# Waiting for a group's gathers and scatters in GpSimd's first loop of a graph-network kernel's node pass

## The chip, the cores and the metric

The kernel runs on one core of one Trainium2 chip. The metric is the device time of one execution in microseconds (us). Before the change the median of three runs is 6162.47 us (6162.44 to 6163.67). The engines are called PE (TensorE), DVE (VectorE), ACT (ScalarE), POOL (GpSimd) and SP (SyncE).

## The reference

A graph of 100,000 nodes with 128 channels and 50,000 edges, sorted by destination, goes through a pre-norm GAT block of three layers and then a pre-norm message-passing block of three layers:

```python
edge_index = jnp.stack([src, dst])
h = jnp.maximum(_layernorm(x, axis=-1), 0.0)
x = x + _L0_gnn_ref(h, edge_index, Ws, att_src, att_dst, bias)      # 3 x: x = x + sigmoid(gat_conv(x))
h = jnp.maximum(_layernorm(x, axis=-1), 0.0)
x = x + _L1_gnn_ref(edge_index, h, edge_weight, We0, ..., bn2)      # 3 x: edge MLP, segment_sum, node MLP
```

Most nodes are the destination of no edge. For these the whole network needs no neighbour, and the kernel computes it in one sweep over all nodes. The nodes that have edges are computed again, with their neighbours, in the later passes, one row ("slot") per edge.

## The kernel before, in words

The program has phases that follow one another, each ended by `end_phase`, which is a barrier of all five engines: a setup, the **node pass** (lines 545 to 905), an edge pass (`edges_pass`), three GAT passes (`gat_pass`) and three passes of the second network (`net_pass`). An edge group is P * U = 128 * 4 = 512 edges; there are GE = 98 groups.

In the node pass two jobs that don't depend on each other run side by side.

- SP, PE, ACT and DVE compute the sweep over all nodes: 196 groups of 512 nodes are loaded by SP, normed, multiplied and turned, and seven results of each group are stored by SP (L597). The order on each engine is written out by lags (`unrolled`).
- POOL issues DMAs alone (`@block.gpsimd`, from L611). Its **first loop** takes each edge group through `load_records` (L619 loads the group's records `p_es`, 16 KB), `gather_x` (L629: four indirect DMAs fetch 128 rows of `x` each into `p_rows`; L634: four indirect DMAs scatter the records into `node_map`, the table from a node to its slot) and `store_x` (L644 stores `p_rows` to `raw_rows`, 256 KB). Its **second loop** can begin when all scatters have landed (the waits on `p_mp` behind the first loop). For each group it loads the source indices (L652, `p_gi`), looks them up in `node_map` by four indirect DMAs (L662, `p_lk`) and stores the answers (L670, `lookups`). At its end POOL waits for the stores and comes to the barrier. The edge pass loads `raw_rows` (SP, L953) and gathers by source.

`pipeline` sets the order in both loops: with stages at lags 0, 1 and 2, step s issues stage 0 of group s, stage 1 of group s-1 and stage 2 of group s-2. The first steps and the last ones are written out and the middle is a `Fori` loop of UX = 4 steps, since each group uses one of four buffers (slots). A semaphore of a slot counts 16 for each DMA, so 64 for four: `p_gx` (printed as p_gathered) counts gathers, `p_mp` (p_mapped) scatters, `p_rs` (p_rows_stored) stores, `p_es` (p_records) record loads. `settle` is a semaphore increment between two waits.

Of the kernel before, what the change touches and what calls it, by code (L numbers as in the profile page):

```python
# [10 lines left out]
U = 4  # L11
GE = -(-E // (P * U))
# [34 lines left out]
UX = 4  # L47
# [36 lines left out]
def pipeline(eng, groups, work, un, base=0):  # L84


    low = min(lag for lag, _ in work)
    work = [(lag - low, fn) for lag, fn in work]
    depth = max(lag for lag, _ in work)
    first = depth + un  # L90
    turns = (groups - first) // un

    def step(s, i):
        for lag, fn in work:
            g = s - lag
            if i is not None or 0 <= g < groups:
                fn(Turn(i, g + base, un, base))

    for s in range(first):
        step(s, None)  # L100
    with eng.Fori(0, turns) as i:
        for k in range(un):
            step(first + k, i)
    for s in range(first + turns * un, groups + depth):
        step(s, None)
# [18 lines left out]
def after_dma(eng, sem, g, each=16, since=0):  # L124

    if g.i is not None or g.c - since >= g.un:
        eng.wait_ge(sem, g.uses(0, each, since))
# [30 lines left out]
def build(nc, x, edges, edge_w, dst_rows, src_lookups, bnd_rows, bnd_cols, bnd_numbers, slot_numbers, node_numbers,  # L158
# [8 lines left out]
    def dram(name, shape, dt=f32):  # L167
        return nc.dram_tensor(name, shape, dt, kind="Internal").ap()
# [4 lines left out]
    raw_rows = dram("raw_rows", [EP, C])  # L173
# [15 lines left out]
    with ExitStack() as ctx:  # L189
        def sb(name, shape, dt=f32, c=None):  # L190
            return (c or ctx).enter_context(nc.sbuf_tensor(name, shape, dt))
# [16 lines left out]
        def settle(eng):  # L208

            if eng.engine not in settled:  # L210
                settled[eng.engine] = nc.alloc_semaphore(name=f"settled_{len(settled)}")
            eng.sem_inc(settled[eng.engine], 1)

        def sems(name, n=4):
            return [sem(f"{name}{k}") for k in range(n)]
# [307 lines left out]
        def slot_rows(t, g):  # L523
            return t[ds(g.at(P * U), P * U), :].rearrange("(p u) c -> p u c", p=P)
# [7 lines left out]
        p_es, p_gx, p_mp, p_rs = (sems(f"p_{k}", UX) for k in ("records", "gathered", "mapped", "rows_stored"))  # L532
        p_gi, p_lk, p_ls = (sems(f"p_{k}", UX) for k in ("src_loaded", "looked_up", "lookups_stored"))
        with ExitStack() as c2:
# [17 lines left out]
            edge_rows = [sb(f"p_rows{k}", [P, U, C], f32, c2) for k in range(UX)]  # L552
# [30 lines left out]
            with nc.Block() as block:  # L583
# [27 lines left out]
                @block.gpsimd  # L611
                def _(q):
                    def load_records(g):
                        b = g.slot
                        after_dma(q, p_gx[b], g, 16 * U)
                        settle(q)
                        after_dma(q, p_mp[b], g, 16 * U)
                        settle(q)
                        q.dma_start(es[b][:, :, :], records[ds(g.at(1), 1), :, :].rearrange("a p w -> (a p) w"))\  # L619
                         .then_inc(p_es[b], 16)  # L620

                    def gather_x(g):
                        b = g.slot
                        q.wait_ge(p_es[b], g.uses())
                        settle(q)
                        after_dma(q, p_rs[b], g)
                        settle(q)
                        for u in range(U):
                            q.indirect_dma_start(  # L629
                                out=edge_rows[b][:, u, :], out_offset=None, in_=x,  # L630
                                in_offset=bass.IndirectOffsetOnAxis(
                                    ap=es[b][:, u, DSTI:DSTI + 1].bitcast(i32), axis=0)).then_inc(p_gx[b], 16)
                        for u in range(U):
                            q.indirect_dma_start(  # L634
                                out=node_map, out_offset=bass.IndirectOffsetOnAxis(
                                    ap=es[b][:, u, OUTL:OUTL + 1].bitcast(i32), axis=0),
                                in_=es[b][:, u, :].bitcast(i32), in_offset=None,
                                bounds_check=N - 1, oob_is_err=False).then_inc(p_mp[b], 16)

                    def store_x(g):  # L640
                        b = g.slot
                        q.wait_ge(p_gx[b], g.uses(1, 16 * U))
                        settle(q)
                        q.dma_start(slot_rows(raw_rows, g), edge_rows[b][:, :, :]).then_inc(p_rs[b], 16)  # L644
                    pipeline(q, GE, [(0, load_records), (1, gather_x), (2, store_x)], UX)
                    for k in range(UX):
                        q.wait_ge(p_mp[k], 16 * U * ((GE - k + UX - 1) // UX))

                    def load_src(g):
                        after_dma(q, p_lk[g.slot], g, 16 * U)  # L650
                        settle(q)
                        q.dma_start(gi[g.slot][:, :], src_lookups[ds(g.at(1), 1), :, :].rearrange(  # L652
                            "a p u -> (a p) u")).then_inc(p_gi[g.slot], 16)

                    def look_up(g):
                        b = g.slot
                        q.wait_ge(p_gi[b], g.uses())
                        settle(q)
                        after_dma(q, p_ls[b], g)
                        settle(q)  # L660
                        for u in range(U):
                            q.indirect_dma_start(  # L662
                                out=lk[b][:, u, :], out_offset=None, in_=node_map,
                                in_offset=bass.IndirectOffsetOnAxis(ap=gi[b][:, u:u + 1], axis=0)).then_inc(p_lk[b], 16)

                    def store_lookups(g):
                        b = g.slot
                        q.wait_ge(p_lk[b], g.uses(1, 16 * U))
                        settle(q)
                        q.dma_start(lookups[ds(g.at(1), 1), :, :, :].rearrange("a p u w -> (a p) u w"),  # L670
                                    lk[b][:, :, :]).then_inc(p_ls[b], 16)
                    pipeline(q, GE, [(0, load_src), (1, look_up), (2, store_lookups)], UX)
                    for k in range(UX):
                        q.wait_ge(p_rs[k], 16 * ((GE - k + UX - 1) // UX))
                        q.wait_ge(p_ls[k], 16 * ((GE - k + UX - 1) // UX))
# [109 lines left out]
                def _(v):  # L785
# [50 lines left out]
                    def newton(g):  # L836
                        if not closes(g):
                            return
                        _, s = tiles_of(g.c // MG)
                        step(V.tensor_tensor(s[0], s[2], s[2], ALU.mult))  # L840
                        seen()
                        step(V.scalar_tensor_tensor(out=s[0], in0=s[0], scalar=-0.5, in1=s[1], op0=ALU.mult, op1=ALU.mult))
                        seen()
                        step(V.scalar_tensor_tensor(out=s[2], in0=s[0], scalar=1.5, in1=s[2], op0=ALU.add, op1=ALU.mult))
                        seen()

                    def shifts(g):
                        if not closes(g):
                            return
                        _, s = tiles_of(g.c // MG)  # L850
                        V.scalar_tensor_tensor(out=s[3], in0=s[3], scalar=-0.5, in1=s[2], op0=ALU.mult, op1=ALU.mult)\
                         .then_inc(shifted, 1)
# [82 lines left out]
        def edges_pass(first_rows, first_gathered):  # L935
# [6 lines left out]
            with ExitStack() as c2:  # L942
# [5 lines left out]
                with nc.Block() as block:  # L948
# [23 lines left out]
                    def _(v):  # L972
# [36 lines left out]
                        def newton(g):  # L1009
                            if g not in ends:  # L1010
                                return
                            _, (a_, b_, y_, f_) = tiles_of(g)
                            norm(V.tensor_tensor(a_, y_, y_, ALU.mult))
                            norm_seen()
                            norm(V.scalar_tensor_tensor(out=a_, in0=a_, scalar=-0.5, in1=b_, op0=ALU.mult, op1=ALU.mult))
                            norm_seen()
                            norm(V.scalar_tensor_tensor(out=y_, in0=a_, scalar=1.5, in1=y_, op0=ALU.add, op1=ALU.mult))
                            norm_seen()
# [1007 lines left out]
```

## Time and profile before

| what | value |
|---|---|
| median of three runs | 6162.47 us |
| the profiled execution's own time | 6175.46 us |
| its span, first to last instruction | 6173.8 us |
| DMAs issued by POOL's first loop | 98 record loads, 392 gathers, 392 scatters, 98 stores |
| DMAs issued by POOL's second loop | 98 index loads, 392 lookups, 98 stores |
| first DMA of POOL's first loop | 63.30 us |
| first DMA of POOL's second loop | 1219.64 us |
| last DMA of POOL's second loop | 1866.27 us |
| first DMA of the edge pass (SP) | 1896.26 us |

All times in rows count from the span's start. In a row of the timeline the first number is the start, the second the duration, and the brackets give the idle time of the engine ahead of it and what ended it. On POOL, a DMA instruction counts as busy while its descriptors are written; the transfer itself runs on the DMA engines afterwards. "issue" in brackets is time in which the engine waited for nothing that the profile shows.

### The profile page before, as it was taken

How to read it: one execution, taken by the hardware profiler on the slowest of the kernel's cores; microseconds unless marked ns; L12 is line 12 of the kernel's file. 1: busy time of each engine (PE TensorE's matmuls, PEld its weight loads, DVE VectorE, ACT ScalarE, POOL GpSimd, SP SyncE). 2: the span in 40 equal slices, each digit the busy share in tenths (PEclk: the TensorE clock that was granted, in tenths of full speed). 3: DMA queues.
4: the chain of work that ended last, by engine and by line, in shares of the span. 5: the costliest groups of instructions: out<-in, count | busy, mean ns of one | idle time of the engine just before them, and what ended most of it. 6: DMA issues, size and time to landing. Idle time of an engine off the chain costs nothing. (4 is left out here: it accounts for less than half of the span.)

```text
span 6173.8 us, 105530 instructions
## 1 busy us (share of the span) xinstructions
PE 4999.9 (81%) x23702; PEld 3000.7 (49%) x23702; DVE 4397.4 (71%) x11923; ACT 3474.3 (56%) x7591; POOL 4265.2 (69%) x4317
## 2 busy tenths in 40 slices
PE   4999999999984678747783777799999997766665
PEld 2666666666651144424442444466656663333332
DVE  7888898888865799858885999656545544444443
ACT  3888888888865766636662666533323323333332
POOL 4777777777775237557756765377677757777777
PEclk9999999999997978968886888899999999999998
DMA  6888888888766666647664887677677764444442
GB/s 199 279 284 292 285 287 291 284 248 245 226 178 207 206 183 202 201 123 204 200 196 139 257 262 261 203 215 222 207 223 236 236 201 140 132 128 125 125 127 88
DMA packets 873056, 1288.61 MB, mean 209 GB/s; under 512 B 290838, under 2 KB 343799, under 8 KB 866139
## 3 DMA queue, kind: packets, MB, share of 16 engines
q1 hardware_dynamic: 729954, 1051.71, 50.9%
q0 software_dynamic: 142688, 232.29, 16.6%
q8 instruction: 148, 2.42, 0.2%
q14 instruction: 266, 2.18, 0.1%
HBM read 634.34 MB, written 654.88 MB: 209 GB/s over the span
## 5 line engine op out<-in xcount | busy, mean ns | idle before, releaser
L1771 POOL DMA_INDIRECT n_xs<-table,n_gi x1176 | 1210.2, 1029 | 569.5 <-issue 343.4
L1477 POOL DMA_INDIRECT g_xs<-table,g_gi x1048 | 1078.0, 1029 | 683.7 <-issue 306.8
L1914 DVE TENSOR_TENSOR_SCAN n_dT<-n_km,n_dT,bank 128x512 f32<-128x512 uint8 x291 | 372.3, 1280 | 1014.1 <-PE bank L1799 983.6
L1874 ACT ACTIVATE n_eT<-bank,edge_b 128x512 f32<-128x512 f32 x294 | 202.2, 688 | 802.3 <-PE bank L1816 802.3
L694 PE MATMUL bank<-n_xT,gat_w 128*128 128x512 f32 (+1 forms) x1176 | 544.2, 599 | 15.5 <-ACT n_xT L755 13.2
L713 PE MATMUL bank<-n_zT,wn 128*128 128x512 f32 (+1 forms) x1176 | 538.5, 594 | 6.6 <-ACT n_zT L755 6.6
L1782 POOL DMA_INDIRECT out_dram<-n_xn,n_eo x392 | 434.2, 1108 | 124.5 <-issue 115.4
L634 POOL DMA_INDIRECT node_map<-p_es x392 | 408.2, 1041 | 119.5 <-issue 113.1
L662 POOL DMA_INDIRECT p_lk<-node_map,p_gi x392 | 393.2, 1003 | 126.3 <-issue 109.5
L629 POOL DMA_INDIRECT p_rows<-in_x_dram,p_es x392 | 386.0, 985 | 124.8 <-issue 112.6
L1590 ACT ACTIVATE g_xw<-g_xs,g_cols 128x128 f32<-128x128 f32 x1176 | 371.0, 387 | 89.0 <-DVE g_cols L1279 52.9
L886 DVE COPY n_ro<-bank 128x512 f32<-128x512 f32 (+1 forms) x392 | 256.5, 685 | 202.4 <-PE bank L723 161.1
L1288 DVE CUSTOM_DVE_ANT_0 g_junk<-g_xs,v_src 128x128 f32<-128x128 f32 x1176 | 271.6, 283 | 171.6 <-DMA g_xs<-table,g_gi 170.8
L1554 PE MATMUL bank<-gat_w,g_acc 128*128 128x128 f32 x2352 | 391.8, 317 | 0.0
L1927 DVE TENSOR_TENSOR_SCAN n_aT<-n_km,n_aT,n_mT 128x512 f32<-128x512 uint8 x291 | 374.0, 1285 | 22.6 <-DVE n_mT L1921 15.0
L859 DVE TENSOR_TENSOR n_xT<-n_xT,n_sg 128x512 f32<-128x512 f32 (+1 forms) x588 | 369.6, 683 | 7.9 <-ACT n_sg L763 3.5
L774 ACT ACTIVATE n_zT<-bank,node_b 128x512 f32<-128x512 f32 (+1 forms) x588 | 359.4, 674 | 22.9 <-PE bank L713 22.3
L1307 DVE TENSOR_TENSOR_SCAN g_acc<-g_gb,g_acc,bank 128x512 f32<-128x512 f32 x291 | 367.3, 1262 | 2.0 <-PE bank L1544 1.8
L1554 PEld LDWEIGHTS bank<-gat_w,g_acc 128*128 128x128 f32 x2352 | 329.4, 217 | 76.0 <-issue 76.0
L763 ACT ACTIVATE n_sg<-bank,gat_b 128x512 f32<-128x512 f32 (+1 forms) x588 | 358.7, 675 | 5.7 <-PE bank L694 5.5
L723 PEld LDWEIGHTS bank<-ident,n_zT 128*128 128x128 f32 (+1 forms) x2352 | 271.1, 142 | 160.1 <-issue 158.2
L723 PE MATMUL bank<-ident,n_zT 128*128 128x128 f32 (+1 forms) x2352 | 309.3, 277 | 37.7 <-DVE n_ro L886 13.3
(274 smaller groups left out, 12217.2 us busy)
## 6 DMA issues: line engine op xcount, KB each, us to landing
table<-n_ro SPq DMA_DIRECT2D x768, 256.0 KB
g_gb<-decays SPq DMA_DIRECT2D x294, 256.0 KB
n_xd<-table SPq DMA_DIRECT2D x294, 256.0 KB
table<-g_xn SPq DMA_DIRECT2D x196, 256.0 KB
g_xo<-table SPq DMA_DIRECT2D x196, 256.0 KB
edge_feats<-n_eT SPq DMA_DIRECT2D x196, 256.0 KB
table<-n_xn SPq DMA_DIRECT2D x196, 256.0 KB
n_ea<-edge_feats SPq DMA_DIRECT2D x196, 256.0 KB
```

Of the source, the lines that this page charges most:

```text
L629: q.indirect_dma_start(out=edge_rows[b][:, u, :], out_offset=None, in_=x, in_offset=bass.IndirectOffsetOnAxis(ap=es[b][:, u, DSTI:DSTI + 1 ...
L634: q.indirect_dma_start(out=node_map, out_offset=bass.IndirectOffsetOnAxis(ap=es[b][:, u, OUTL:OUTL + 1].bitcast(i32), axis=0), in_=es[b][: ...
L662: q.indirect_dma_start(out=lk[b][:, u, :], out_offset=None, in_=node_map, in_offset=bass.IndirectOffsetOnAxis(ap=gi[b][:, u:u + 1], axis=0 ...
L694: T.matmul(banks[2 + m][:, :, 0:p], lhsT=gat_w[:, m, :], rhs=xT[m][g][:, :, 0:p], start=True, stop=True).then_inc(d_mm[m], 1)
L713: T.matmul(banks[2 + m][:, :, 0:p], lhsT=wn[m][:, 0, :], rhs=zT[m][g][:, :, 0:p], start=True, stop=True).then_inc(c_mm[m], 1)
L723: last = T.transpose(banks[5 + m][0:p, k, :], zT[m + 1][g][:, k, 0:p], ident[:, :])
L1477: q.indirect_dma_start(out=xs[g % XR][:, u, :], out_offset=None, in_=tables[l], in_offset=bass.IndirectOffsetOnAxis(ap=gi[(g - G0) % 6][:, ...
L1554: last = T.matmul(to[:, u, :], lhsT=acc[g % 3][:, u * P:(u + 1) * P], rhs=gat_w[:, l, :], start=False, stop=True, skip_group_check=True)
L1771: q.indirect_dma_start(out=xs[g][:, u, :], out_offset=None, in_=tables[L], in_offset=bass.IndirectOffsetOnAxis(ap=gi[g][:, u, slot_word:sl ...
L1782: q.indirect_dma_start(out=out, out_offset=bass.IndirectOffsetOnAxis(ap=eo[g][:, u, OUTF:OUTF + 1].bitcast(i32), axis=0), in_=xn[g][:, u, ...
L1914: V.tensor_tensor_scan(in_order(dT[g][:, :]), kept(g), in_order(flat_banks[1]), 0.0 if begins(g) else carry(dT[g.before(1)]), ALU.mult, AL ...
L1927: V.tensor_tensor_scan(in_order(aT[g][:, :]), kept(g), in_order(mT[g][:, :]), 0.0 if begins(g) else carry(aT[g.before(1)]), ALU.mult, ALU. ...
```

## The change

`store_x` is gone as a stage of its own. Its wait for the four gathers and its store are now in `gather_x`, between the gathers and the scatters, and behind the scatters the same function waits for them to land. The pipeline has two stages, at lags 0 and 1. The DMAs are the same in number and size.

```diff
                                     ap=es[b][:, u, DSTI:DSTI + 1].bitcast(i32), axis=0)).then_inc(p_gx[b], 16)
+                        q.wait_ge(p_gx[b], g.uses(1, 16 * U))
+                        settle(q)
+                        q.dma_start(slot_rows(raw_rows, g), edge_rows[b][:, :, :]).then_inc(p_rs[b], 16)
                         for u in range(U):
                             q.indirect_dma_start(
                                 out=node_map, out_offset=bass.IndirectOffsetOnAxis(
                                     ap=es[b][:, u, OUTL:OUTL + 1].bitcast(i32), axis=0),
                                 in_=es[b][:, u, :].bitcast(i32), in_offset=None,
                                 bounds_check=N - 1, oob_is_err=False).then_inc(p_mp[b], 16)
-
-                    def store_x(g):
-                        b = g.slot
-                        q.wait_ge(p_gx[b], g.uses(1, 16 * U))
+                        q.wait_ge(p_mp[b], g.uses(1, 16 * U))
                         settle(q)
-                        q.dma_start(slot_rows(raw_rows, g), edge_rows[b][:, :, :]).then_inc(p_rs[b], 16)
-                    pipeline(q, GE, [(0, load_records), (1, gather_x), (2, store_x)], UX)
+                    pipeline(q, GE, [(0, load_records), (1, gather_x)], UX)
```

One group on POOL inside the first loop's repeated body, before the change (slots are the digits behind the names; a wait in brackets is on semaphores and stands ahead of the instruction):

```order
L629 DMA p_rows2<-in_x_dram,p_es2 128x128 [waits p_records2,p_rows_stored2]
L629 DMA p_rows2<-in_x_dram,p_es2 128x128 x3
L634 DMA node_map<-p_es2 100000x8 x4
L644 ISA [waits p_gathered1]
L644 DMA raw_rows<-p_rows1 128x512
L619 ISA [waits p_gathered0,p_mapped0]
L619 DMA p_es0<-records 128x32
```

The same place on POOL after the change (the lines below L629 have moved by a few):

```order
L629 DMA p_rows1<-in_x_dram,p_es1 128x128 [waits p_records1,p_rows_stored1]
L629 DMA p_rows1<-in_x_dram,p_es1 128x128 x3
L635 ISA [waits p_gathered1]
L635 DMA raw_rows<-p_rows1 128x512
L637 DMA node_map<-p_es1 100000x8 x4
L619 ISA [waits p_mapped1,p_gathered3,p_mapped3]
L619 DMA p_es3<-records 128x32
```

Before, the store behind the gathers of slot 2 is that of slot 1, and its wait is for gathers that were issued one group earlier; the wait on p_mapped ahead of a load is for scatters of two groups earlier. Now the store waits for the gathers issued just ahead of it, and the next load for the scatters issued just ahead of it. The records of the next group are still loaded one group ahead.

The end of the first loop on POOL, before:

```order
L629 DMA p_rows1<-in_x_dram,p_es1 128x128 [waits p_records1,p_rows_stored1]
L629 DMA p_rows1<-in_x_dram,p_es1 128x128 x3
L634 DMA node_map<-p_es1 100000x8 x4
L644 DMA raw_rows<-p_rows0 128x512 [waits p_gathered0]
L644 DMA raw_rows<-p_rows1 128x512 [waits p_gathered1]
L652 DMA p_gi0<-in_src_lookups_dram 128x4 [waits p_mapped3,p_mapped2,p_mapped0,p_mapped1]
```

and after:

```order
L629 DMA p_rows1<-in_x_dram,p_es1 128x128 [waits p_mapped0,p_records1,p_rows_stored1]
L629 DMA p_rows1<-in_x_dram,p_es1 128x128 x3
L635 DMA raw_rows<-p_rows1 128x512 [waits p_gathered1]
L637 DMA node_map<-p_es1 100000x8 x4
L651 DMA p_gi0<-in_src_lookups_dram 128x4 [waits p_mapped1,p_mapped3,p_mapped2,p_mapped0]
```

Both versions wait for the last scatters ahead of the second loop; the last two stores, which stood together at the end, now stand each within its group.

## Rows read from the trace of the kernel before

**Rows 1.** The page: the span, and busy time of each engine.

```profile
span 6173.8 us, 105530 instructions
PE 4999.9 (81%) x23702; PEld 3000.7 (49%) x23702; DVE 4397.4 (71%) x11923; ACT 3474.3 (56%) x7591; POOL 4265.2 (69%) x4317
```

**Rows 2.** Stretches: length, busy us of each engine, granted clock, DMA share, GB/s.

```profile
63.30:1219.64 1156.34, 1124.19 (x5595) 725.64 (x5596) 1023.31 (x2876) 997.80 (x2071) 909.03 (x981) 1.00 0.86 282
1219.64:1866.87 647.23, 606.82 (x3026) 394.99 (x3024) 518.20 (x1409) 518.47 (x1068) 507.10 (x588) 0.97 0.75 220
1866.87:1896.26 29.39, 1.07 (x4) 0.68 (x4) 1.38 (x2) 0.00 (x0) 0.00 (x0) 0.50 0.12 48
```

**Rows 3.** POOL's waits, 60 to 1220 us: total, times, longest.

```profile
POOL node_map L634 <- issue: 113.1, 371, 0.3
POOL p_rows L629 <- issue: 112.6, 370, 0.3
```

**Rows 4.** Groups of POOL's instructions, 60 to 1217 us: busy us, mean ns, idle before.

```profile
L634 POOL DMA_INDIRECT node_map<-p_es x392 | 408.2, 1041 | 119.5 <-issue 113.1 <-DMA p_rows<-in_x_dram,p_es 5.5 <-DMA p_es<-records 0.9
L629 POOL DMA_INDIRECT p_rows<-in_x_dram,p_es x392 | 386.0, 985 | 124.8 <-issue 112.6 <-DMA p_es<-records 9.4 <-DMA p_rows<-in_x_dram,p_es 2.7
L644 POOL DMA_DIRECT2D raw_rows<-p_rows x98 | 58.9, 601 | 0.0
L619 POOL DMA_DIRECT2D p_es<-records x98 | 58.0, 592 | 56.9 <-POOLq L205 56.9
```

**Rows 5.** POOL's timeline: ends of the first loop, and start of the second.

```profile
70.38 1.01 POOL L629 DMA_INDIRECT p_rows<-in_x_dram,p_es  x1 [5.79 <-DMA p_es<-records]
...
1205.11 1.00 POOL L629 DMA_INDIRECT p_rows<-in_x_dram,p_es  x1 [0.30 <-issue]
...
1214.47 0.97 POOL L634 DMA_INDIRECT node_map<-p_es  x1 [0.30 <-issue]
1215.43 1.17 POOL L644 DMA_DIRECT2D raw_rows<-p_rows  x2
1219.64 1.10 POOL L652 DMA_DIRECT2D p_gi<-in_src_lookups_dram  x2 [3.03 <-issue]
```

**Rows 6.** POOL's timeline: places of the second loop, and its end.

```profile
1234.24 0.94 POOL L662 DMA_INDIRECT p_lk<-node_map,p_gi  x1 [0.30 <-issue]
1235.18 0.59 POOL L670 DMA_DIRECT2D lookups<-p_lk  x1
...
1243.50 0.58 POOL L670 DMA_DIRECT2D lookups<-p_lk  x1 [1.80 <-DMA p_lk<-node_map,p_gi]
...
1849.98 0.59 POOL L670 DMA_DIRECT2D lookups<-p_lk  x1
...
1856.23 0.59 POOL L670 DMA_DIRECT2D lookups<-p_lk  x1
...
1861.82 0.60 POOL L670 DMA_DIRECT2D lookups<-p_lk  x1
1866.27 0.57 POOL L670 DMA_DIRECT2D lookups<-p_lk  x1 [3.85 <-DMA p_lk<-node_map,p_gi]
```

**Rows 7.** POOL's waits, 1220 to 1900 us: total, times, longest.

```profile
POOL lookups L670 <- DMA p_lk<-node_map,p_gi: 6.4, 3, 3.9
```

**Rows 8.** Tile raw_rows: POOL's 256 KB stores, from issue to landing.

```profile
DMA to landing us min/median/max: 2.4/3.9/6.5
```

**Rows 9.** SP's queue, 1860 to 1900 us: end of the node pass, start of the edge pass.

```profile
1873.90 9.27 SPq L597 DMA_DIRECT2D out_dram<-n_ro  x2
1896.26 1.50 SPq L953 DMA_DIRECT2D en_rows<-raw_rows  x3
```

**Rows 10.** DVE's waits, 1800 to 1900 us: total, times, longest.

```profile
DVE n_ro L886 <- DMA table<-n_ro: 35.9, 8, 8.0
DVE n_ro L888 <- DMA out_dram<-n_ro: 15.9, 3, 12.1
```

## The prediction

> **What bounds the kernel now.** I first read the page's busy times [rows 1]: no engine is busy all the time, so the bound changes from phase to phase, and only the phase that the change touches counts. The stretches [rows 2] show that phase, the node pass, cut where POOL changes from its first to its second loop and where it ends. In the first stretch PE is busy for 1124.19 of 1156.34 us at a full granted clock, so the sweep over the nodes is bound by PE there; the DMA engines are at 0.86. In the short last stretch no engine works to speak of: POOL is through, and SP's last stores are on their way. The next phase begins at 1896.26 us [rows 9], because SP's stores land last. POOL's last instruction ends at 1866.27 + 0.57 = 1866.84 us [rows 6]. With some 4.5 us for its store to land and for the barrier (2.4 us for the quickest store that POOL issues [rows 8], and the rest my allowance for the barrier), POOL would let the next phase begin at about 1871.3 us. So POOL has **a slack of only about 25 us** over the whole node pass.
>
> Then POOL itself. Its waits [rows 3] are 0.3 us "issue" gaps ahead of each indirect DMA, 113.1 and 112.6 us in all, and nothing else of size: POOL never waits for a transfer in the first loop. It is bound by writing descriptors. The groups [rows 4] give the work of an edge group: 4 gathers of 0.985 us, 4 scatters of 1.041 us, a store of 0.601 us and a load of 0.592 us, which is 9.30 us, and with eight gaps of 0.30 us 11.70 us. The timeline agrees: from the first gather of the first group to that of the last it is (1205.11 - 70.38) / 97 = 11.70 us a group [rows 5]. The landings are hidden because the store waits for gathers that are a whole group old.
>
> **The change, part by part.** Number and size of the DMAs stay, so the 11.70 us stay. Two waits come in, each 98 times, and each is for transfers that were issued immediately before. Queued behind the waiting instruction on POOL is everything it still has to do: the store, the scatters, the next group, the whole second loop and the barrier, for which all engines wait.
>
> *The wait for the scatters* has one instance in the trace of before, at the end of the first loop. The last scatter ends at 1214.47 + 0.97 = 1215.44 us, and POOL can go on, at L652, at 1219.64 us [rows 5]: 4.2 us from the end of the last issue to the next instruction, waking included (the two stores between lie inside it). This one exists already, so 97 are new: 97 x 4.2 = 407 us. As a lower bound I take 2.4 us, the quickest landing of a POOL DMA [rows 8]. The store that now stands ahead of the scatters in POOL's queue lands 3.9 us after its issue at the median [rows 8]. Issuing four scatters takes 4 x (1.04 + 0.30) = 5.4 us, so it is mostly gone when the last scatter leaves, and I cost the swap at nothing.
>
> *The wait for the gathers* isn't there before, so I bound it by the lookups, which are gathers as well. From below: 2.4 us again. From above: a store of the second loop waits for lookups that are one group old, and a group takes 1856.23 - 1849.98 = 6.25 us [rows 6]. Only 3 of the 98 stores had to wait [rows 7], and one of these is the last, which has no group between. So a gather is usually back within 6.2 us. The one direct sight is the end: the last lookup ends at 1861.82 us and its store starts at 1866.27 us [rows 6], 4.45 us. I take 4.5 us, near the middle of the bounds: the rows of x are longer and the DMA engines fuller than at that place, but the queue ahead of the gathers will be empty. 98 x 4.5 = 441 us.
>
> *The first loop* would thus end at 1219.64 + 407 + 441 = 2068 us. From about 1885 us on the sweep over the nodes is through and POOL has the DMA engines alone. At 11.70 + 8.7 = 20.4 us a group, (1885 - 70) / 20.4 = 89 groups lie before that, and 9 behind it, in which I let both waits fall to 2.4 us: 9 x (8.7 - 4.8) = 35 us back. That makes 2033 us.
>
> *The second loop* does the same work, but alone. Before, it took 647.23 us [rows 2]. Between the stores of 1235.18 and 1861.82 us lie 96 groups of 6.53 us [rows 6]; at the undisturbed 6.25 us it is 27 us less, so 620 us, ending at 2653 us. With 4.5 us for landing and barrier the edge pass begins at 2657 us in place of 1896.26: **761 us later**. Nothing behind that barrier is changed, and nothing of the added time can be made up there, since no engine crosses it.
>
> *What the change takes away.* The sweep shares the DMA engines with a slower POOL. At its end DVE waits 35.9 + 15.9 us for stores [rows 10], and some of that may go, but it is no longer the sweep that ends the phase. Cost and gain: nothing.
>
> The sum is made against the profiled execution's 6175.46 us. The median of the runs lies 13.0 us below it, and I carry the difference over: 6162.5 + 761 = 6923, or **6920 us**.
>
> **The Trainium skill's rule.** The 4.2 us and 4.45 us are each read from one place. The Trainium skill, page "DMA: Bandwidth & Descriptors", section "Anatomy of one DMA — SWDGE (gpsimd) path", gives a DMA from GpSimd a fixed cost of about 2.0 us and adds its bytes at 436 GB/s. By that rule a 64 KB gather is done 2.15 us after its start and a scatter of 4 KB about 2.0 us after, both nearer to this trace's 2.4 us than to 4.2 and 4.45 us. The rule, as an estimate, would lead to the first rival below.
>
> **The rivals.**
>
> *Quick landings (0.12).* With only one group in POOL's queue at a time, both waits could fall to the 2.4 us of the quickest landing [rows 8] throughout. Then the first loop ends at 1219.64 + 97 x 2.4 + 98 x 2.4 = 1688 us, the second takes its old 647 us beside the sweep, and with 4.5 us the edge pass begins at 2340 us: 443 us later, 6606 us. Against it: at the end of the first loop nothing was behind the last scatters but two stores, and 4.2 us it was.
>
> *Slow gathers (0.10).* The second group of lookups, whose last one ended at 1235.18 us, let its store go at 1243.50 us [rows 6]: 8.3 us. If the sweep's traffic makes all gathers as slow as that, a group takes 11.70 + 8.3 + 4.2 = 24.2 us, 75 are done by 1885 us, and the other 23 follow at 11.70 + 4.8 = 16.5 us, to 2265 us. The second loop and the barrier add 624.5 us: 993 us later, 7156 us. Against it: 95 of 98 lookup groups were quicker.
>
> *Not slower, or faster (0.02).* POOL's first loop is half of a phase that SP's stores end, so waiting costs nothing until the slack is gone. That decides at 25 / 98 = 0.25 us a group for both waits together: below it the phase still ends with SP, at 6162 us, and if the thinner traffic of POOL also took away all 51.8 us of DVE's waits for stores [rows 10], the phase would end with POOL, up to 25 us earlier, at 6137 us. For it speaks that the waits hide wholly today. Against it: each wait would have to be over when it is reached, and both places where the trace shows one cost over 4 us.
>
> That the change does not do what it says I leave out: the order shows both waits directly behind what they wait for.
>
> **How the numbers follow.** The forecast has 0.76. Its own range goes from waits of 3.2 us each (first loop to 1219.64 + 195 x 3.2 = 1844 us, second 640 us, 592 us later: 6754) to gathers of 6.2 us (22.1 us a group, 82 done by 1885 us, 16 at 16.5 us, first loop to 2147 us, 875 us later: 7038). I give 6750 to 7060, which holds about 8 in 10 with little of either rival. A measurement of this kernel tells 0.2%, some 12 us, from no change. Slower takes the forecast and both priced rivals, 0.98; the last rival is split evenly between same and faster, 0.01 each.
>
> **What would show it.** Right: in POOL's waits of the first loop, the store waits about 4 us for DMA p_rows and the record load about 4 us for node_map, 98 times each; gathers start some 20 us apart; each DMA instruction still takes about 1 us; PE, DVE and ACT idle from about 1890 us until POOL ends near 2650 us; from the edge pass on all is as before, shifted. Wrong: groups that follow at under 17 us (quick landings) or over 23 us (slow gathers), a second loop whose groups are not near 6.25 us, or an edge pass that starts before 2400 us.

## The result, and the profile after

| | median us | range, runs | ratio to before, 95% interval |
|---|---|---|---|
| before | 6163.14 | 6159.89 to 6171.31, 8 | |
| after | 6911.37 | 6892.44 to 6913.46, 8 | 1.1206 [1.1194, 1.1219] |

The kernel is 748 us slower; 6920 us was forecast. The profiled execution of after took 6899.58 us, 11.8 us less than the median of its runs, and that of before 12.3 us more than its own. The two spans therefore differ by 724.0 us only.

The page of after, first the span and the busy times, which answer to [rows 1], then four lines of the 40 slices (each 172 us; PEclk is the granted clock of TensorE in tenths of full speed):

```profile
span 6897.8 us, 105605 instructions
...
PE 5005.5 (73%) x23702; PEld 3002.8 (44%) x23702; DVE 4398.1 (64%) x11923; ACT 3473.3 (50%) x7591; POOL 4225.7 (61%) x4317
...
PE   5999999999600004587667847778998998776765
...
POOL 3444444444468886157477567626776775777777
PEclk9999999999855557888878978888999999999998
...
GB/s 196 263 267 268 271 266 268 264 271 247 161 26 6 6 6 188 189 198 207 154 177 207 204 145 262 262 252 199 222 222 208 236 234 191 126 132 127 128 127 90
```

The engines do the same work in nearly the same busy time (POOL in 1% less). What is new are the slices in which PE stands at 0, POOL at 8 and the DMA engines move 6 GB/s: POOL works alone.

The same stretches as [rows 2], cut at the same events (columns as there):

```profile
63.53:2015.14 1951.61, 1731.43 (x8624) 1120.04 (x8624) 1543.85 (x4286) 1516.24 (x3138) 903.34 (x980) 0.95 0.72 239
2015.14:2630.65 615.51, 0.00 (x0) 0.00 (x0) 0.00 (x0) 0.00 (x0) 492.33 (x588) 0.50 0.08 6
2630.65:2637.40 6.75, 0.00 (x0) 0.00 (x0) 0.00 (x0) 0.00 (x0) 0.00 (x0) 0.50 0.01 2
```

POOL's first loop is busy for 903.34 us as against 909.03 us [rows 2], but takes 1951.61 us in place of 1156.34 us. In the whole second loop nothing else runs. The waits of POOL from 60 to 2700 us say what filled the first loop, where [rows 3] knew gaps of 0.3 us only:

```profile
POOL raw_rows L635 <- DMA p_rows<-in_x_dram,p_es: 422.1, 98, 8.2
POOL p_es L619 <- DMA node_map<-p_es: 270.7, 73, 7.6
...
POOL p_es L619 <- issue: 101.0, 23, 8.3
...
POOL p_gi L651 <- DMA node_map<-p_es: 1.9, 1, 1.9
```

The store waits 98 times for its group's gathers, 422.1 / 98 = 4.31 us. The wait for the scatters is spread over several rows: 73 are put down to the DMA, and most of 23 others fall under "issue", because the releaser could not be named. (270.7 + 101.0) / 96 gives 3.87 us each.

Two groups in POOL's timeline of after, one beside the sweep and one alone:

```profile
994.21 0.95 POOL L629 DMA_INDIRECT p_rows<-in_x_dram,p_es  x1 [0.30 <-issue]
999.40 0.59 POOL L635 DMA_DIRECT2D raw_rows<-p_rows  x1 [4.25 <-DMA p_rows<-in_x_dram,p_es]
...
1004.68 0.97 POOL L637 DMA_INDIRECT node_map<-p_es  x1 [0.30 <-issue]
1008.82 0.57 POOL L619 DMA_DIRECT2D p_es<-records  x1 [3.18 <-DMA node_map<-p_es]
...
1968.03 0.57 POOL L619 DMA_DIRECT2D p_es<-records  x1 [2.05 <-DMA node_map<-p_es]
...
1972.74 0.94 POOL L629 DMA_INDIRECT p_rows<-in_x_dram,p_es  x1 [0.30 <-issue]
1975.92 0.59 POOL L635 DMA_DIRECT2D raw_rows<-p_rows  x1 [2.24 <-DMA p_rows<-in_x_dram,p_es]
...
1980.69 0.97 POOL L637 DMA_INDIRECT node_map<-p_es  x1 [0.30 <-issue]
1983.71 0.58 POOL L619 DMA_DIRECT2D p_es<-records  x1 [2.05 <-DMA node_map<-p_es]
```

Each DMA takes as long to issue as before. The waits behind the fourth gather and the fourth scatter are 4.25 and 3.18 us beside the sweep, 2.24 and 2.05 us without it. SP's queue shows the phase's end, which answers to [rows 9]:

```profile
1881.14 9.60 SPq L597 DMA_DIRECT2D out_dram<-n_ro  x2
2637.40 1.50 SPq L952 DMA_DIRECT2D en_rows<-raw_rows  x3
```

The sweep's last stores leave SP at much the same time as before (1881.14 us, 1873.90 us in [rows 9]). The edge pass begins 2637.40 - 1896.26 = 741 us later. In DVE's waits of after, 1800 to 2660 us, one wait holds nearly all of this:

```profile
DVE en_st L986 <- DMA en_rows<-raw_rows: 753.8, 4, 749.7
DVE n_ro L885 <- DMA table<-n_ro: 38.0, 7, 8.4
```

From the barrier to the end it is 4260.4 us, and 4277.5 us before. No engine's work changed there, and the 17 us are of the size by which runs of one kernel differ (11 and 21 us in the table). The waits for stores at the sweep's end, some of which I thought might go, stayed: 38.0 us in the second row, and 35.9 us in [rows 10].

### The profile page after: what moved, and what is told of

Its sections match the earlier page's. It is cut to its first block and busy times, and to the rows that moved or that the text cites. A ratio compares the mean times of both kernels' runs of the same rounds, so it can differ in the third digit from the quotient of the medians.

```text
span 6897.8 us, 105605 instructions
## 1 busy us (share of the span) xinstructions
PE 5005.5 (73%) x23702; PEld 3002.8 (44%) x23702; DVE 4398.1 (64%) x11923; ACT 3473.3 (50%) x7591; POOL 4225.7 (61%) x4317
## 3 DMA queue, kind: packets, MB, share of 16 engines
q14 instruction: 266, 2.18, 0.1%
## 5 line engine op out<-in xcount | busy, mean ns | idle before, releaser
L1057 PE MATMUL bank<-ident,en_h 128*128 128x128 f32 x392 | 69.2, 303 | 832.1 <-ACT en_h L1041 831.9
L1041 ACT ACTIVATE en_h<-en_rows,en_ms 128x128 f32<-128x128 f32 x392 | 160.9, 488 | 814.7 <-DVE en_ms L1023 814.7
L986 DVE BATCH_NORM_STATS2 en_st<-en_rows 128x6 f32<-128x128 f32 x392 | 83.0, 268 | 753.9 <-DMA en_rows<-raw_rows 753.8
L629 POOL DMA_INDIRECT p_rows<-in_x_dram,p_es x392 | 387.8, 989 | 133.0 <-issue 127.4
L661 POOL DMA_INDIRECT p_lk<-node_map,p_gi x392 | 378.0, 964 | 120.8 <-issue 91.0
L1057 PEld LDWEIGHTS bank<-ident,en_h 128*128 128x128 f32 x392 | 44.3, 149 | 928.5 <-ACT en_h L1041 928.5
```

The source lines that it names most:

```text
L629: q.indirect_dma_start(out=edge_rows[b][:, u, :], out_offset=None, in_=x, in_offset=bass.IndirectOffsetOnAxis(ap=es[b][:, u, DSTI:DSTI + 1 ...
L661: q.indirect_dma_start(out=lk[b][:, u, :], out_offset=None, in_=node_map, in_offset=bass.IndirectOffsetOnAxis(ap=gi[b][:, u:u + 1], axis=0 ...
```

## The experiments

The theory: both waits cost the landing of DMAs that were just issued, one after the other on POOL. With some 25 us of it POOL has used up its slack, and all that is more moves the barrier. The rivals: the two waits are one emptying of POOL's queue, so either alone costs nearly all; it is the missing stagger of groups that costs, whatever is waited for; POOL has no slack. The first four runs share one set of runs of the kernel before (6167.14 us), the last three another (6167.73 us).

### The gather wait alone

```diff
                                 bounds_check=N - 1, oob_is_err=False).then_inc(p_mp[b], 16)
-                        q.wait_ge(p_mp[b], g.uses(1, 16 * U))
-                        settle(q)
```

This is against the changed kernel.

> The changed kernel without its wait for the scatters; the wait for the gathers stays. Theory (each wait costs its own landing, one after the other on POOL): 98 gather waits of 4.3 us as in the changed kernel's profile, first loop to 1220 + 422 = 1642 us, 37 groups of the second loop beside the sweep at 6.53 us and 61 alone at 6.25 us, edge pass 380 us later than before: about 6540 us (6490 to 6590). Rival (the two waits are one emptying of POOL's DMA queue, so that the wait that is left also pays for the other): near the changed kernel, over 6800 us.

Measured: 6614.49 us (6609.93 to 6617.13), ratio to before 1.0727 [1.0709, 1.0745]. The rival is refuted, since 297 us of the 748 are gone, but the kernel is 75 us slower than the theory has it. That is above the range I gave. From POOL's waits, 60 to 2340 us, and its timeline, and last the same wait in the changed kernel up to 1700 us:

```profile
POOL raw_rows L635 <- DMA p_rows<-in_x_dram,p_es: 493.8, 98, 8.6
...
1716.33 1.14 POOL L649 DMA_DIRECT2D p_gi<-in_src_lookups_dram  x2 [4.43 <-issue]
```

```profile
POOL raw_rows L635 <- DMA p_rows<-in_x_dram,p_es: 356.6, 81, 8.2
```

The wait for the gathers is 493.8 / 98 = 5.04 us here and 4.31 us in the changed kernel. That makes 98 x 0.73 = 72 us: the second loop begins at 1716 us and not at the 1642 us I had put down. Little of this is due to the changed kernel's last groups, which run without the sweep: up to 1700 us its wait is 356.6 / 81 = 4.40 us, so some 98 x 0.64 = 63 us come back when the scatters are not waited for. The two waits are not quite additive.

### The scatter wait alone

```diff
                                 bounds_check=N - 1, oob_is_err=False).then_inc(p_mp[b], 16)
+                        q.wait_ge(p_mp[b], g.uses(1, 16 * U))
+                        settle(q)
```

This is against the kernel before; the store stays one group late.

> The kernel before with the wait for the scatters alone added behind them; the store keeps its old place, one group late. Theory: 97 scatter waits of 3.85 us, 373 us; first loop to 1593 us, 45 groups of the second loop beside the sweep, 53 alone, edge pass 330 us later: about 6490 us (6440 to 6540). Rival (one emptying of the queue): the four gathers now lie in the queue ahead of the scatters, so the wait pays for both, over 6800 us.

Measured: 6575.64 us (6574.12 to 6581.83), ratio 1.0664 [1.0647, 1.0682]. Again the rival is refuted, and again there are some 85 us more than expected, which is above the range I gave. POOL's waits, 60 to 2300 us:

```profile
POOL raw_rows L646 <- DMA node_map<-p_es: 402.2, 96, 8.4
...
POOL p_es L619 <- issue: 29.6, 92, 0.7
...
POOL raw_rows L646 <- issue: 4.8, 1, 4.8
```

(402.2 + 4.8) / 97 = 4.20 us a wait, 3.87 us in the changed kernel, and each is followed by 0.3 us more ahead of the record load (29.6 / 92), which is not there before [rows 4]. Both single waits together cost (6614 - 6167) + (6576 - 6167) = 856 us, and both in one kernel 748 us. POOL's slack of some 23 us (below) is spent in each single run and only once in the changed kernel, so additive waits would have given 856 + 23 = 879 us there. The rows account for about the 131 us between: 72 us for the gathers, 97 x 0.33 = 32 us for the scatters and 29.6 us of gaps. Only some 9 us of it (98 x 0.09, the gathers' 4.40 us as against 4.31 us) come from the sweep's end; the rest is not additive.

### Both waits behind the scatters

```diff
-                        q.wait_ge(p_gx[b], g.uses(1, 16 * U))
-                        settle(q)
-                        q.dma_start(slot_rows(raw_rows, g), edge_rows[b][:, :, :]).then_inc(p_rs[b], 16)
                         for u in range(U):
                             q.indirect_dma_start(
...
                                 bounds_check=N - 1, oob_is_err=False).then_inc(p_mp[b], 16)
+                        q.wait_ge(p_gx[b], g.uses(1, 16 * U))
+                        settle(q)
+                        q.dma_start(slot_rows(raw_rows, g), edge_rows[b][:, :, :]).then_inc(p_rs[b], 16)
                         q.wait_ge(p_mp[b], g.uses(1, 16 * U))
```

This is against the changed kernel.

> The changed kernel with both waits behind the scatters: gathers, scatters, wait for gathers, store, wait for scatters, still no stagger of groups. Theory: issuing four scatters takes 5.4 us and so covers a gather's 4.3 us; the store's 0.6 us lies inside the scatters' 3.85 us, so about 3.3 us a group are left, 320 us, edge pass 280 us later: about 6440 us (6400 to 6520). Rival 1 (one emptying of the queue): over 6800 us. Rival 2 (it is the missing stagger of groups that costs, whatever is waited for where): within 100 us of the changed kernel's 6911.

Measured: 6482.19 us (6468.48 to 6506.68), ratio 1.0506 [1.0483, 1.0529]. Groups are as little staggered as in the changed kernel, all the same waits are there, and 429 us of 748 are gone. Both rivals are refuted. POOL's waits, 60 to 2220 us:

```profile
POOL p_es L619 <- DMA node_map<-p_es: 248.0, 73, 8.2
...
POOL raw_rows L641 <- DMA p_rows<-in_x_dram,p_es: 26.5, 13, 3.5
```

Only 13 of the 98 gather waits are left, 26.5 us in all: issuing four scatters covers the rest.

### The store behind the scatters

```diff
                         q.wait_ge(p_gx[b], g.uses(1, 16 * U))
                         settle(q)
-                        q.dma_start(slot_rows(raw_rows, g), edge_rows[b][:, :, :]).then_inc(p_rs[b], 16)
                         for u in range(U):
                             q.indirect_dma_start(
...
                                 bounds_check=N - 1, oob_is_err=False).then_inc(p_mp[b], 16)
+                        q.dma_start(slot_rows(raw_rows, g), edge_rows[b][:, :, :]).then_inc(p_rs[b], 16)
                         q.wait_ge(p_mp[b], g.uses(1, 16 * U))
```

> The changed kernel with the store of the rows moved behind the scatters, ahead of their wait. Theory (the store ahead of the scatters does not hold them up, so its 0.6 us of issue only moves into the wait): 97 x 0.6 = 58 us less than the changed kernel, about 6853 us. Rival (the 256 KB store in front of the scatters lengthens their landing): the wait loses more than the 0.6 us, under 6800 us.

Measured: 6850.47 us (6847.06 to 6862.82), ratio 1.1118 [1.1099, 1.1137]: 61 us less than the changed kernel, as expected. So costing the swap of store and scatters at nothing was right within some 10 us. POOL's waits, 60 to 2580 us, agree:

```profile
POOL node_map L636 <- DMA p_rows<-in_x_dram,p_es: 447.0, 98, 8.1
POOL p_es L619 <- DMA node_map<-p_es: 226.1, 73, 6.9
...
POOL node_map L636 <- issue: 89.6, 294, 0.3
POOL p_es L619 <- issue: 83.8, 23, 7.2
```

From the last scatter to the next record load it is now the store's 0.60 us of issue and a wait of (226.1 + 83.8) / 96 = 3.23 us, 3.83 us together; it was 3.87 us with the store in front, which thus did not lengthen the scatters' landing to speak of. The wait for the gathers is 4.56 us in place of 4.31 us, but it now stands ahead of a scatter, and only 294 of the 392 gaps of 0.3 us ahead of scatters are left: the difference is of the size of such a gap, and slower gathers are not shown.

### The sweep's last stores cut, in the kernel before

SP stores the last groups from 106 partitions. The Trainium skill, page "DMA: Bandwidth & Descriptors", section "Why a DMA increments its semaphore by 16 and not by 1", has a DMA use the largest number of engines up to 16 that divides its partitions: 2 for 106, and 16 and 10 for 96 and 10. No view here shows the engines one by one. What the trace shows is that the last two of these stores hold SP for 9.27 us [rows 9].

```diff
+            def pieces(g):
+                return [(0, P)] if parts(g) == P else [(0, WIDE), (WIDE, LP)]
...
-                            sp.dma_start(group_of(macro_rows(to, g, first), g), of[g][0:parts(g), :, :])\
-                              .then_inc(landed[g.c % 2], 16)
+                            rows = group_of(macro_rows(to, g, first), g)
+                            for lo, hi in pieces(g):
+                                sp.dma_start(rows[lo:hi, :, :], of[g][lo:hi, :, :]).then_inc(landed[g.c % 2], 16)
```

WIDE is 96, and the waits for these stores count the added ones.

> The kernel before with the 28 stores of the sweep's last, 106-partition groups cut into 96 and 10 partitions. Theory (before the change SP's last stores end the node pass, each of 4.3 us on SP, and POOL has 25 us of slack): the sweep's end comes forward until POOL ends the phase, 15 to 25 us faster, about 6140 us. Rival (POOL is what ends the phase already, or the tail is not the stores): no change, within 8 us.

Measured: 6140.00 us (6128.60 to 6144.41), ratio 0.9951 [0.9937, 0.9965], 28 us faster than before. SP's queue, and then the end of POOL's second loop:

```profile
1831.06 3.44 SPq L606 DMA_DIRECT2D out_dram<-n_ro  x4
1869.43 1.31 SPq L961 DMA_DIRECT2D en_rows<-raw_rows  x3
```

```profile
1862.10 0.57 POOL L678 DMA_DIRECT2D lookups<-p_lk  x1 [2.18 <-DMA p_lk<-node_map,p_gi]
```

SP has issued its last store at about 1834 us; in [rows 9] it was 1883 us. Now the phase ends 1869.43 - (1862.10 + 0.57) = 6.76 us behind POOL's last store, in the changed kernel 6.75 us behind it: POOL ends the phase in both. The gain is more than the 15 to 25 us expected, since POOL itself is through 4.2 us earlier (1862.67 us as against 1866.84 us): its last wait is 2.18 us here and was 3.85 us [rows 6]. This is the version that beats both kernels.

### The same cut in the changed kernel

> The changed kernel with the same cut of the last stores. Theory (now POOL ends the phase some 740 us after SP): no change against the changed kernel, 6911 within 12 us. Rival (the sweep's end still counts): 15 to 25 us faster than the changed kernel.

Measured: 6866.87 us (6856.23 to 6883.67), ratio to before 1.1134 [1.1116, 1.1151]. This is 45 us less than the changed kernel, and I had expected nothing. So my expectation failed. The rival (the sweep's end still counts) gives too little, and the barrier still waits for POOL alone. Stretches of the changed kernel, and then of this one, columns as in [rows 2], show where the time went:

```profile
1700.00:1800.00 100.00, 88.95 (x444) 57.95 (x443) 72.18 (x195) 70.47 (x141) 42.98 (x48) 0.97 0.60 206
1800.00:1905.00 105.00, 46.08 (x219) 29.38 (x217) 25.01 (x55) 32.29 (x64) 43.25 (x49) 0.75 0.39 128
1905.00:1980.00 75.00, 0.00 (x0) 0.00 (x0) 0.00 (x0) 0.00 (x0) 42.94 (x49) 0.50 0.12 37
```

```profile
1700.00:1800.00 100.00, 94.23 (x482) 61.53 (x481) 77.86 (x220) 77.45 (x155) 50.85 (x57) 1.00 0.71 233
1800.00:1905.00 105.00, 29.02 (x155) 19.21 (x153) 15.27 (x24) 21.22 (x42) 55.22 (x63) 0.67 0.33 105
1905.00:1980.00 75.00, 0.00 (x0) 0.00 (x0) 0.00 (x0) 0.00 (x0) 42.54 (x47) 0.50 0.13 36
```

From 1700 to 1905 us POOL issues 57 + 63 = 120 DMAs with the cut stores and 48 + 49 = 97 without; from 1905 us on both are equal. 23 DMAs are 2.3 groups, and at 1983.71 - 1968.03 = 15.7 us for a group alone that makes 36 us, about the 34 us by which the edge pass starts earlier (2603.43 as against 2637.40 us). The sweep's traffic also ends earlier with the cut stores, at some 1840 us, so shorter stretches are compared: first the changed kernel, 1740 to 1800 and 1860 to 1905 us, then this one, 1740 to 1800 us, each with POOL's wait for the gathers in it. From 1740 to 1800 us both kernels issue six of the last groups' stores, uncut or cut.

```profile
1740.00:1800.00 60.00, 48.95 (x240) 31.63 (x239) 38.90 (x113) 36.64 (x71) 24.62 (x28) 0.94 0.54 192
POOL raw_rows L635 <- DMA p_rows<-in_x_dram,p_es: 15.2, 3, 5.2
1860.00:1905.00 45.00, 2.99 (x12) 2.21 (x12) 3.39 (x5) 0.00 (x0) 18.27 (x21) 0.50 0.20 70
POOL raw_rows L635 <- DMA p_rows<-in_x_dram,p_es: 9.5, 2, 4.8
```

```profile
1740.00:1800.00 60.00, 54.23 (x274) 34.76 (x272) 45.00 (x139) 44.37 (x87) 31.33 (x35) 1.00 0.70 230
POOL raw_rows L643 <- DMA p_rows<-in_x_dram,p_es: 11.5, 4, 3.2
```

A wait for gathers is 5.07 us beside the uncut stores at a DMA share of 0.54, 4.75 us with little else but these stores at 0.20, and 2.88 us beside the cut ones at 0.70. So the uncut stores had held up POOL's waits, and at a lower DMA share. The remaining 11 us of the 45 lie behind the barrier or between runs.

### The scatter wait in one group of four

```diff
+                        if b == 0:
+                            q.wait_ge(p_mp[b], g.uses(1, 16 * U))
+                            settle(q)
```

This stands behind the scatters in the kernel before.

> The kernel before with the wait for the scatters in one group of four (25 of 98). From the run with all 98 waits, which cost POOL's first loop 455 us, one wait costs 4.6 us; 24 new ones 111 us. Theory (25 us of it fill POOL's slack): about 86 us slower, 6250 us. Rival (no slack, all of it counts): 111 us slower, 6275 us.

Measured: 6255.80 us (6240.93 to 6263.87), ratio 1.0147 [1.0132, 1.0163]: 88 us slower (81 to 101 by the interval), as the theory has it and less than the rival's 111 us. The timeline of POOL and SP's queue give the slack:

```profile
1341.10 1.10 POOL L655 DMA_DIRECT2D p_gi<-in_src_lookups_dram  x2 [3.06 <-issue]
...
1978.86 0.57 POOL L673 DMA_DIRECT2D lookups<-p_lk  x1 [2.18 <-DMA p_lk<-node_map,p_gi]
```

```profile
1986.19 1.50 SPq L956 DMA_DIRECT2D en_rows<-raw_rows  x3
```

POOL's second loop begins 121.5 us later than in [rows 5], the edge pass 89.9 us later than in [rows 9]. Of the 31.6 us between, 8.9 are a quicker second loop (637.8 us from first DMA to last, 646.6 us before), and 22.7 us are slack: the next phase begins 6.76 us behind POOL's last store here and began 29.42 us behind it before.

## Why the prediction was right, and where it was off

*What bounds the kernel.* Right. That the sweep's stores ended the phase and POOL stood just behind is shown by the cut stores (28 us faster in the kernel before). The slack is smaller by my allowance for the barrier: POOL's last store to the next phase takes 6.75 us and not 4.5, so 1896.26 - 1866.84 - 6.75 = 22.7 us.

*The two waits.* Right. Seven groups run without the sweep, from 1905 us on; in the timeline their waits sum to 16.7 us for gathers, and to 12.7 us for the six of the scatters that are listed as waits. That leaves (422.1 - 16.7) / 91 = 4.46 us and (270.7 + 101.0 + 1.9 - 12.7) / 91 = 3.97 us beside the sweep, where 4.5 and 4.2 us were taken. The scatters had one instance in the trace of before, at the end of the first loop and beside the sweep, as they are in the change. That the price of the gathers came out is luck. It was read at the last lookups, and these ran beside the 106-partition stores: with these cut, or gone by then as in the run with one wait in four, the same wait is 2.18 us in place of 3.85 us. "Only 3 of the 98 stores had to wait" was also a misreading: in POOL's waits from 1220 to 1900 us, 6 more stores stand behind gaps that are put down to "issue":

```profile
POOL lookups L670 <- issue: 5.4, 6, 1.5
```

So up to 9 of 98 had to wait, by 1.5 us at most in these six, which moves the bound of 6.2 us little.

*The first loop's end.* 2033 us were forecast and 2015.14 us came. Two terms were off. **The step that was wrong in kind** is "From about 1885 us on the sweep over the nodes is through and POOL has the DMA engines alone". The last stores stood in the way until about 1905 us, as the run with the cut stores shows, and then the waits fell to 2.24 + 2.05 us, less than the 2.4 us each that I had let them fall to. In the sum this is small: 89 groups at 8.7 us and 9 at 4.8 us were 817 us, 91 at 8.43 us and 7 at some 4.5 us are 799 us. Most of the 18 us is the other term, the scatters at 4.2 us where 3.97 us were measured: 91 x 0.23 = 21 us.

*The second loop.* 620 us forecast, 615.51 us measured: bound by issuing, at 6.25 us a group, as said.

*The sum.* The edge pass was to start 761 us later and starts 741 us later; the medians differ by 748 us. Of the 20 us, 18 are those of the first loop's end; a second loop 4 us shorter and a barrier 2 us longer change little.

*The rivals.* Quick landings (2.4 us): they exist, but only with the sweep gone. The Trainium skill, page "DMA: Bandwidth & Descriptors", section "Anatomy of one DMA — SWDGE (gpsimd) path", has about 2 us for a GpSimd DMA: the trace agrees there (2.24 and 2.05 us), and has twice that beside the sweep. Slow gathers (8.3 us): the longest single wait is 8.2 us, the mean half of it. Not slower: decided by 22.7 us of slack against 796 us by which the first loop ends later.

What stays open is why one wait alone is dearer than beside the other: 5.04 us as against 4.40 us for the gathers, 4.20 us as against 3.87 us for the scatters. In both kernels other DMAs of POOL may still be under way in front (the scatters of the last group, the gathers). That the waits are longer behind these in POOL's queue fits, but no run takes the earlier DMAs away, and the DMA engines are also a little busier there (from 600 to 1200 us a share of 0.82 and 0.83, and 0.80 in the changed kernel).

## What to carry to other kernels

An engine that "never waits" in the profile may owe this to a stagger alone: before one moves a wait next to its DMA, price it by the few places where the trace shows the engine waiting for a fresh DMA (a loop's end), ask what traffic ran beside them, and multiply by the trips. Count the slack in us against the engine that ends the phase, not by busy shares: POOL at 0.79 of its time looked free, and 22.7 us were all it had. If groups must be waited for one by one, put independent issues between a DMA and its wait, which took back 429 of 748 us here.

## What the runs showed of the hardware that was not expected

The landing of a small DMA hangs on how other transfers are spread, not on the mean load alone. With the sweep's 106-partition stores under way, POOL's wait for gathers was 5.07 us at a mean DMA share of 0.54 and 4.75 us at 0.20; with these stores cut into 96 and 10 partitions it was 2.88 us at 0.70. Which DMA engines carried the stores no view shows. A wait also costs more than the landing: in the run with the scatter wait alone each was followed by 0.3 us in the mean ahead of a record load that had no gap before [rows 4].
